# One edge step per layer stands in the key phase in place of the feed-forward phase

## The edit

In layers 1 to 3 the key phase holds five edge steps in place of four, and the feed-forward phase 14 in place of 15. The steps of a layer stay 27, and layer 0 keeps its 4 and 15 (its feed-forward share is worked out from the sum, which is the same). The windows follow from the number of steps: in the key phase 56 slots are split in 5 (11 or 12 slots each) in place of 4 (14 each), so that the eight parts stand in 6 or 7 slots in place of 9; in the feed-forward phase 56 slots are split in 14 (4 each) in place of 15 (3 or 4). Nothing else is changed.

```diff
         REST = {"keys": 5, "values": 1, "queries": 1, "feed": 1}
-        SHARES = {"keys": 4, "values": 5, "queries": 3, "feed": 15}
+        SHARES = {"keys": 5, "values": 5, "queries": 3, "feed": 14}
         FIRST = {"queries": 4, "feed": NSTEP - (L - 1) * sum(SHARES.values()) - 4}
```

## The program it belongs to

```python
xn = _layernorm(x, axis=-1)
x = x + gnn(xn, edge_index, ...) + mix(xn, ...)
x = x + experts(_layernorm(x, axis=-1), ...)

# gnn: attention of each edge, softmax and sum by destination (8 heads of 32)
e = leaky_relu(a_src[src] + a_dst[dst], 0.2)
m = segment_max(e, dst)
e = exp(e - m[dst])
alpha = e / segment_sum(e, dst)[dst]
out = segment_sum(xh[src] * alpha[:, :, None], dst)

# mix: four layers of
h = layernorm(x, ln1_g, ln1_b)
q = softmax(split(h @ Wq) * scale, axis=-1)
k = softmax(split(h @ Wk) * scale, axis=-2)     # over all nodes
v = split(h @ Wv)
context = einsum('bhnd,bhne->bhde', k, v)
x = x + einsum('bhnd,bhde->bhne', q, context) @ Wo + bo
h = layernorm(x, ln2_g, ln2_b)
x = x + gelu(h @ W1 + b1) @ W2 + b2             # 256 -> 1024 -> 256
...
```

## Where the time went without the edit

| what | value |
|---|---|
| time, median of 3 runs | 4320.34 us (4314.82 to 4332.16) |
| time of the profiled execution | 4325.76 us |
| its span | 4323.0 us |
| PE (TensorE) busy | 3140.0 us, 73% |
| DVE (VectorE) busy | 3065.4 us, 71% |
| POOL (GpSimd) busy | 2440.8 us, 56% |
| ACT (ScalarE) busy | 1566.9 us, 36% |
| gathers (line 709), 1600 of them | 2067.6 us busy, 919.8 us idle before them |
| mean granted TensorE clock | 0.859 of full speed |

### Its profile

One profiled execution on the slowest core, in us unless ns is written; L12 is line 12 of the kernel. 1 busy time (PEld: TensorE's weight loads), 2 busy tenths in 40 slices (PEclk: granted clock), 3 DMA queues, 4 the chain that ended last, 5 costly groups with the idle time before them and its releaser, 6 DMA issues. The chain is left out here.

```text
span 4323.0 us, 52554 instructions
## 1 busy us (share of the span) xinstructions
PE 3140.0 (73%) x16064; PEld 2739.1 (63%) x16064; DVE 3065.4 (71%) x6499; ACT 1566.9 (36%) x3504; POOL 2440.8 (56%) x1882
## 2 busy tenths in 40 slices
PE   5493689976776999567689976777999046098890
PEld 4382568865655888456578865655888035098890
DVE  7434988777778888776888777688887377055547
ACT  5460144535422544443144435423444014032222
POOL 2457468887753888777458886853887440500006
PEclk8796889988898999789999987898999575599995
DMA  8443456667854666777456667853666740222214
GB/s 229 118 116 87 133 147 176 166 174 204 222 165 115 179 166 167 199 208 211 124 149 169 165 181 207 215 163 112 169 167 176 151 138 1 71 75 78 77 55 123
DMA packets 423109, 642.77 MB, mean 149 GB/s; under 512 B 217662, under 2 KB 350390, under 8 KB 409556
## 3 DMA queue, kind: packets, MB, share of 16 engines
q0 software_dynamic: 229152, 234.57, 22.2%
q10 hardware_dynamic: 67032, 251.55, 19.7%
q1 hardware_dynamic: 126768, 155.02, 13.0%
HBM read 347.66 MB, written 293.26 MB: 148 GB/s over the span
## 5 line engine op out<-in xcount | busy, mean ns | idle before, releaser
L709 POOL DMA_INDIRECT mix_got<-node_rows_dram,tok_ie x1600 | 2067.6, 1292 | 919.8 <-issue 478.8
L793 DVE SCALAR_TENSOR_TENSOR mix_got<-mix_got,mix_same_in 125x264 f32<-125x264 f32 x1500 | 749.0, 499 | 52.8
L1043 PE MATMUL mix_ps<-mix_w,mix_uT 128*125 128x256 f32 x3200 | 706.2, 379 | 0.0
L1053 PE MATMUL mix_ps<-mix_hT,mix_w 128*128 128x250 f32 x3200 | 703.4, 378 | 0.9 <-ACT mix_uT L1201 0.8
L1043 PEld LDWEIGHTS mix_ps<-mix_w,mix_uT 128*125 128x125 f32 x3200 | 600.5, 188 | 89.0
L1053 PEld LDWEIGHTS mix_ps<-mix_hT,mix_w 128*128 128x128 f32 x3200 | 606.8, 192 | 69.8 <-ACT mix_uT L1201 1.6
L777 DVE TENSOR_TENSOR mix_got<-mix_got 125x512 f32<-125x512 f32 x800 | 549.9, 687 | 116.7 <-ACT mix_got L1078 98.9
L1201 ACT ACTIVATE mix_uT<-mix_ps,mix_b 128x250 f32<-128x250 f32 x800 | 320.6, 473 | 207.1 <-PE mix_ps L1053 206.4
L1860 POOL DMA_INDIRECT coll_got<-ybuf_dram,held_slot x50 | 68.5, 1371 | 487.9 <-PEq L1837 473.0
L1120 ACT ACTIVATE mix_hT<-mix_ps,mix_ln 128x250 f32<-128x250 f32 x400 | 201.5, 558 | 269.1 <-PE mix_ps L938 192.7
L1108 ACT ACTIVATE mix_xhat<-x_X,mix_shifts,mix_rstd 125x256 f32<-125x256 f32 x400 | 218.7, 602 | 218.2 <-DVE mix_shifts L821 126.3
(11 more groups left out here) (334 smaller groups left out, 5628.2 us busy)
## 6 DMA issues: line engine op xcount, KB each, us to landing
edge_out_dram<-mix_got ACTq DMA_DIRECT2D x100, 1904.0 KB
mix_hL<-hT_dram SPq DMA_DIRECT2D x200, 250.0 KB, 3.6
mix_got<-node_rows_dram,tok_ie POOLq DMA_INDIRECT x1600
hT_dram<-mix_hT SPq DMA_DIRECT2D x100, 250.0 KB
edge_out_dram<-mix_got ACTq DMA_DIRECT2D x100, 221.0 KB
exp_w<-in_L_ffn_w_dram ACTq DMA_DIRECT2D x16, 1024.0 KB
mix_w<-in_L_mix_W_dram ACTq DMA_DIRECT2D x8, 1024.0 KB, 10.3
exp_tok<-buf_dram SPq DMA_DIRECT2D x32, 246.0 KB
```

Source lines behind the costliest of these rows:

```text
L709: pool.indirect_dma_start(got[:, b, c, 0:D + HEADS], None, dram["node_rows"], bass.IndirectOffsetOnAxis(ap=ie[:, e:e + 1], axis=0)).then_i ...
L793: edge.link(dve.scalar_tensor_tensor(out=got[:, b, c, 0:D + HEADS], in0=past, scalar=same_in[:, s % 2, c:c + 1], in1=got[:, b, c, 0:D + HE ...
L1043: last = pe.matmul(tok(ps[6 + g.b])[:, t, :], uT[:, g.b, f, t * P:(t + 1) * P], w2[:, f, :], start=(f == 0), stop=(f == FC - 1))
L1053: last = pe.matmul(feat(ps[2 + f // 2])[:, f % 2, :], w1[:, kc, f * 128:(f + 1) * 128], hT[:, g.b, kc, :], start=(kc == 0), stop=(kc == KC ...
```

## Forecast, written ahead of the run

The prediction took TensorE to bound the feed-forward phase and a relay between ScalarE and VectorE the key phase. About 0 us back and about 5 us more per layer, 15 us over three, gave 4336 us, range 4314 to 4372.

## Timing with the edit

Run time stayed within half a per cent, up by 0.43%.

The changed kernel takes 4343.22 us (median of 6 runs, 4337.15 to 4344.63) beside 4319.82 us for the kernel before on the same chip (6 runs, 4312.78 to 4332.16). The ratio is 1.0043, with an interval of 1.0030 to 1.0055: slower by 13 to 24 us. It lies in the predicted range of 4314 to 4372 us.

The account below looks back on a forecast made before the run.

Parts of the forecast that it names:

- The feed-forward phase gives nothing back: Feed-forward phase: TensorE sets the pace, its down projection never waits, so taking out an edge step returns about 0 us.
- Idle time takes up most of the fifth step: Key phase: five windows of 24.7 us (123 us) against four of 29.5 (118 us), about 5 us more per layer.
- the 3 us per window: Key phase: allowance for VectorE's remaining wait, added to 21.7 us of VectorE work in each five-step window.
- The rival that the windows stay at 29.5 us: Key phase: wait per step stays, adding 29.5 us in each of three layers, near 4408 us; no separate chance given.
- the second bound: Key phase: gathers at 1.57 us each need 25 us per step, close to the new window.
- Layer 1: First of the three changed layers: perhaps a few us extra, as its preceding feed-forward phase keeps 15 steps.

## Review

### Why the prediction was right

**The main cause.** The kernel is slower (ratio 1.0043, 1.0030 to 1.0055) because the key phases of layers 1 to 3 grew by 10.0, 6.5 and 6.7 us in the profiled executions, 23.2 us together, while nothing came back from the feed-forward phases (-0.6 us in each of two). In the key phase the fifth step adds 17.0 us of VectorE work (83.85 to 100.86 us in layer 2; the prediction put about 18), and VectorE's wait for ScalarE's key copies falls only by 11.4 us (31.5 to 20.1); the rest of the work lengthens the phase. How much is left over hangs on where the work stands: with the same five steps, their eight parts spread over 8 or 9 slots (places between the layer's instructions) in place of 6 or 7, that wait fell to 13.5 us and the phase took 123.4 us in place of 128.3.

**The feed-forward phase gives nothing back: right.** The prediction took 0 us, because the down projection of TensorE never waits there. VectorE did 17.9 us less in that phase, and the phase lost 0.6 us. The prediction left out that the end of the phase is VectorE's, not TensorE's: the last matmul of layer 1 before the change ended by 1739.7 us, and VectorE's edge work ran on in front of the next layer's statistics at 1752.2 us. From the next to last residual (the addition of the down projection to x) to the statistics 19.3 us passed before and after alike (1732.91 to 1752.21 and 1743.44 to 1762.73 us). The last step has the same four slots whether 14 or 15 steps share the phase, and it was luck for the prediction that this tail stayed as it was. With 12 steps in layer 0 its slots are five and the tail took 15.0 us, most of the 5 us by which that phase was shorter. That points to the layout of the last window, not to the number of steps; no run changed the one without the other.

**Idle time takes up most of the fifth step: right, and tested.** The prediction set five windows of 24.7 us against four of 29.5 (a window runs from the logits of one step to those of the next), about 5 us per layer; measured were 6.5 to 10.0. With the store of the normalised groups left out, whose landing ScalarE waits for, the fifth step cost 13.3 us (105.33 to 118.60 us) in place of 7.2. Where VectorE has little idle time (15.1 us in front of its maxima with four steps and no store), the step pays most of its 17 us; where it has more (31 to 33 us), most of the step hides in it.

**The term that was too small** is the 3 us per window that the prediction allowed for the wait that is left; it measured 20.1 to 22.9 us over five windows, 4 to 4.6 us each, so about 5 to 8 us per layer were missing. It came out smaller in the sum, since the phase before was longer than four times the one window that was read, 121.8 us in place of 118: two misses that partly cancel, so that the sum came as near as it did is in part luck. The prediction saw that VectorE waits for ScalarE, but not what ScalarE waits for. In the changed kernel its stop comes once per step and is for a DMA: the edge store, which writes the 2.1 MB of a finished step to DRAM and is issued with the next step's exponentials, delays the 250 KB store of a normalised group of nodes, and until that has landed ScalarE may not overwrite the group's buffer. With the edge stores of one key phase cut to a sixteenth, ScalarE's wait there went from 31.6 to 3.0 us and the phase from 128.3 to 117.8 us, shorter than with four steps and whole stores. In the key phase of layer 0, where no edge step runs, that wait is 0.0 to 0.7 us. ScalarE's wait alone doesn't set the phase, though: with the parts spread wider it was longer (39.8 us) and the phase shorter.

**The rival that the windows stay at 29.5 us** (near 4408 us) did not happen: the second window shrank to 23.3 us. The gathers, named as the second bound, didn't stop VectorE in the key phase: the trace has no wait for gathered rows in front of its logits in any of the three key phases. With 14 of 16 gathers of a step left out the phase of layer 2 took 119.3 us and ScalarE's wait 22.6 us, so their part there looks like one of traffic. The prediction added nothing for the gathers, because the feed-forward phase gives a step back to GpSimd. For the key and value phases that reason is too simple. GpSimd works ahead by three buffers only, and there its one long stop is for a free buffer, that is, for an edge store to land: over the two phases of a layer it came to 17.0, 21.0 and 21.5 us before the change (layers 1 to 3) and 4.3, 7.1 and 7.9 us after it. The rest is gathers and the gaps between their issues, so what these two phases had to spare for gathers is nearly used up.

**Layer 1** lost more (10.0 us) than the others. The prediction had left room for that, because of the 15 steps in front of it; but the same key phase took 131.08 and 130.07 us in two kernels alike up to there, 121.12 and 122.83 us in two with four steps, and 129.46 us behind 12 feed-forward steps in place of 15, so the reason isn't shown.

**Looser parts would not have saved it.** With the eight parts of a step spread over 8 or 9 slots in place of 6 or 7, the key phases were back at 121.6 to 124.1 us, but the value phases grew by 3.4 to 6.6 us each, and the kernel stayed slower than before by a ratio of 1.0039 (1.0028 to 1.0050). In the value phase the gathers bind: with most of them left out in layer 3 it took 115.8 us, against 136.6 in layer 1 of the same kernel with all of them. VectorE's waits for gathered rows in the three value phases rose from 35.8 to 59.9 us in sum when the parts were spread, so what was gained in the key phase was, as far as these waits show, given back in a phase that waits for rows.

The Trainium skill, page "DMA: Bandwidth & Descriptors", section "Issuing engines are not separate DMA queues", says that transfers started by ScalarE, SyncE or GpSimd run on the same 16 DMA engines and interleave. The runs agree: the store of a group goes out on SyncE's queue and the edge store on ScalarE's, and ScalarE's wait for the first in the key phase of layer 2, 5 stops of 6.3 us on average, fell to 3.0 us in all when the second was cut to a sixteenth.

### What to carry to other kernels

Before work is moved into an engine's idle time, ask what that idle time is made of: here VectorE's was a chain of VectorE, ScalarE and a store that each new step lengthens itself, so a step of 17 us found room for 11 us in 31.5 us of idle time. Ask too how the work is laid out in it: the same step with its parts spread wider cost the phase 1.6 us in place of 6.5. Taking work away from an engine that isn't the bottleneck of its phase returned nothing here, 0.6 us for 17.9 us of VectorE work; look at the tail that the next phase waits for before hoping for more. A phase that gets shorter can hand its gain to the next one, so read the marks of the phases behind it too before a local gain is counted.

### What the runs showed of the hardware

- A small store can take far longer beside a large one on another queue. The 250 KB store of a group that ScalarE had written by 1800.6 us was waited for until 1811.3 us in the key phase after the change, over 10 us; with the edge store cut to a sixteenth the store of a group written by 1789.8 us had landed by 1794.2 us, 4.5 us later, and ScalarE waited for it for 0.57 us.
- In a kernel with the gathers of one value phase mostly left out (layer 3) and those of another kept (layer 1), the DMA engines' busy share was 0.58 in place of 0.79, and the phase took 115.8 in place of 136.6 us at nearly the same busy time of VectorE (86.6 and 87.7 us); the row with all gathers comes first:

```profile
1075.80:1212.20 136.40, 95.23 (x504) 83.37 (x504) 87.72 (x192) 55.76 (x165) 110.48 (x86) 0.84 0.79 214
2690.40:2806.00 115.60, 90.55 (x508) 80.55 (x509) 86.60 (x192) 55.41 (x165) 25.51 (x21) 0.88 0.58 177
```
